# Exponential scores 34 slots behind the maxima, rows stored in another order, maximum rows issued by ScalarE

## The chip, the cores and the metric

One core of a Trainium2 chip runs the whole program, a two-layer network in fp32 on 8 x 512 tokens of width 128. The metric is the device time of one execution in microseconds. Engines: TensorE (PE, its weight loads PEld), VectorE (DVE), ScalarE (ACT), GpSimd (POOL) and SyncE (SP), which here only issues DMAs. A "q" behind an engine's name (SPq, ACTq) is that engine's queue issuing a DMA.

## The reference, cut to what matters

The change lies in layer 0, attention followed by a mixture of experts. With x of shape (8, 512, 128):

```
qkv    = x @ Wqkv.T + bqkv            # reshaped to (B, 16 heads, 512, 24), 8 dims a head
q,k,v  = split(qkv)
attn   = softmax(q @ k^T / sqrt(8))   # over 512 keys, for each of 16 heads
vals   = (attn @ v).reshape(B, S, D)  # then @ Wo.T + bo
s      = softmax(u @ centroids.T + b) # 16 experts, top 2 kept as gates g
routed = sum_e g_e * (u @ Wr_e.T + br_e);  out = u + routed + shared
```

The reshape mixes tokens and heads: a head of a batch is 32 consecutive tokens (BLK) with 16 groups of features (NJ), a sequence of 512. Softmax needs each row's maximum first. Layer 1 (a scan layer and a second mixture of experts) follows and is not touched.

## The kernel before, in words

**Blocks, tiles, units, slots.** Layer 0 works through 8 blocks (a batch of 512 tokens), each of four tiles of 128 tokens, each of 16 units (four heads times four groups of 128 rows). One Python loop over slots, `for G in SLOTS` with `k, l = divmod(G, 64)`, is written out for every engine; an engine executes in slot order whatever its lines say for that slot, in the order in which they stand. Slot G is one maximum unit (L893, `max_unit`): a matmul of 48 rows (three bf16 parts of q and k, rows 0 to 47 of the arrays QT and KT) into the PSUM pair MX, then VectorE's row maximum over 512 columns into `nmax` (L1593). LAGX slots later the same unit runs as an exponential unit (L901): the same scores with q and k in the other roles, from rows 64 to 111, plus three rows 112 to 114 that subtract the maximum, into the pair EX, then ScalarE's exponential into E (L1307). `weighted` (L926) multiplies four such units with the values into AV, from slot LAGV on.

**Maximum rows.** When the 16 units of tile t are done, GpSimd splits the negative maxima into three bf16 parts (`split_max`, L683, slot 1 of the next 16), TensorE transposes them (L967, slot 3), ScalarE copies them to nmT (L1311, slot 3), and SyncE issues four DMAs of 3 KB from nmT into rows 112 to 114 of QT (L508 to L513, slot 4). The first exponential unit of the tile waits for all four (L907). With LAGX = 26 it stands in slot 10 of those 16.

**Rows of q and k.** While block k runs, the rows of block k+1 are made: TensorE projects q and k (L984, slots 23 and 27), ScalarE adds the bias (L1330), GpSimd splits each into three bf16 parts (`split`, L657) and copies each part into the order of the other array (`reorder`, L675). SyncE stores the parts to DRAM (`store_rows`, L478) and loads them back in the layout of QT and KT (`load_rows`, L485), waiting in `load_rows` until the store has landed. There are four kinds: 0 and 1 are q and k for the maxima, 2 and 3 are the reordered q and k for the exponentials. The order before is 0, 2, 1, 3 (L515). SyncE has no other pacing than these waits, and everything it issues stands in one order, the maximum rows between the stores and the loads. Zeros for two scratch arrays are issued there too (L522).

**Experts.** The gates of block k+1 are transposed on TensorE (`gT`, L1015), copied and stored by ScalarE (L1339 to L1345), and come back broadcast to 128 partitions as `xg` in loads that ScalarE issues (`gates_in`, L1287, three buffers of two experts). GpSimd multiplies them with the input (`gated_input`, L705), and TensorE runs one expert (`expert`, L912) about every four slots (LXP).

**Outputs.** VectorE transposes AV (L1599), GpSimd divides by the row sums (L733), and TensorE turns the values (`vT`), projects them (`so`) and turns them back (`back`), all through one PSUM bank, MS, whose users take turns in the order MS_ORDER (L389), each waiting until the one before has been emptied.

Of the kernel before, what the change touches and what calls it, by code (L numbers as in the profile page):

```python
# [13 lines left out]
P = 128  # L14
# [4 lines left out]
BLK = S // HEADS  # L19
# [17 lines left out]
WIN = 64  # L37
UNITS = TILES * NU
LAGX = 26
LAGV = 31  # L40
# [21 lines left out]
def build(nc, d, out):  # L62
    ctx = ExitStack()
    with ctx:
# [322 lines left out]
        SLOTS = range(-WIN, WIN * B + 48)  # L387

        MS_ORDER = {}  # L389
        for G in SLOTS:  # L390
            k, l = divmod(G, WIN)
            for what, at, n in (("xT", 7, k + 1), ("v", V_AT[-1], k), ("lg", 15, k + 1), ("q", 23, k + 1), ("k", 27, k + 1),
                                ("vT", 31, k - 1), ("so", 39, k - 1), ("back", 43, k - 1), ("gT", 47, k + 1)):
                if l == at and 0 <= n < B:
                    MS_ORDER[what, n] = len(MS_ORDER)
            if G in (55, 59):
                MS_ORDER["taps", (G - 55) // 4] = len(MS_ORDER)
# [63 lines left out]
        def _(sp):  # L461
# [16 lines left out]
            def store_rows(K, kind):  # L478
                sp.wait_ge(split_step, 14 * K + (4, 11, 7, 14)[kind])
# [139 lines left out]
        def _(pool):  # L619
# [37 lines left out]
            def split(K, side, step):  # L657
                n = 14 * K + 7 * side + step
# [16 lines left out]
            def reorder(K, side, part):  # L675
                pool.wait_ge(split_step, 14 * K + 7 * side + 4)
# [35 lines left out]
            for G in SLOTS:  # L712
# [1296 lines left out]
```

## Time and profile before

| | us |
|---|---|
| median of 3 runs (lowest, highest) | 1204.4 (1202.54, 1212.23) |
| the profiled execution | 1202.77 |
| its span, first to last instruction | 1200.6 |
| TensorE busy | 847.7 (71% of the span) |
| VectorE busy | 690.9 (58%) |
| ScalarE busy | 548.1 (46%) |
| GpSimd busy | 538.9 (45%) |
| mean granted TensorE clock | 0.847 of full speed |

The attention stage goes from about 68 us, where the first maximum unit starts, to about 800 us. The span in 40 equal slices of 30 us, in which a digit is the busy share in tenths, shows a pattern that returns every three slices, one block:

```profile
PE   0177697597597597597597599849348755889891
```

Reading aid: in all views times are microseconds from the start of the span, mean durations of one instruction are nanoseconds where a view says ns, and "idle before" is the time that an engine stood still ahead of an instruction, with what ended it.

### The profile page before, as it was taken

Reading aid. Unit: us, or ns where it says so; the run is one execution under the profiler, and the core shown is the slowest. Engines: PE = TensorE matmul, PEld = TensorE weight load, DVE = VectorE, ACT = ScalarE, POOL = GpSimd, SP = SyncE. Lnnn points to the kernel's source line nnn. Section 1 sums busy time; section 2 is a strip of 40 time slices with the busy share of each in tenths; the row PEclk is TensorE's granted clock in tenths of the full one; section 3 lists DMA queues with packets and bytes.
Section 4 is the critical chain, followed back from the end, with each engine's and each line's share of the span. In section 5 each row is a group of like instructions: output and inputs, shape, how many; then the busy total and the mean of one; then the engine's idle time right before and its main releaser. Section 6 shows DMA issues by size and latency. Waiting matters only on the chain.

```text
span 1200.6 us, 18356 instructions
## 1 busy us (share of the span) xinstructions
PE 847.7 (71%) x6570; PEld 419.3 (35%) x6570; DVE 690.9 (58%) x1263; ACT 548.1 (46%) x1067; POOL 538.9 (45%) x621
## 2 busy tenths in 40 slices
PE   0177697597597597597597599849348755889891
PEld 0032232132132132132132133128235434677781
DVE  5735465475475475475475476244988965344337
ACT  1203454364364364454454365534236553566552
POOL 1737248248149149149149053016734686112232
PEclk9999789789799798798798699656778986799996
DMA  6565816716625626626626621010000058788432
GB/s 177 131 159 150 177 63 150 160 64 149 160 76 144 153 74 144 156 78 142 165 66 148 160 64 41 6 10 1 0 1 1 0 140 205 196 242 268 135 88 70
DMA packets 125676, 135.44 MB, mean 113 GB/s; under 512 B 23177, under 2 KB 111138, under 8 KB 123938
## 3 DMA queue, kind: packets, MB, share of 16 engines
q1 hardware_dynamic: 114082, 96.45, 34.0%
q10 hardware_dynamic: 9472, 33.82, 8.8%
q0 software_dynamic: 2048, 4.21, 1.0%
q8 instruction: 43, 0.70, 0.2%
q14 instruction: 31, 0.25, 0.1%
HBM read 97.79 MB, written 36.27 MB: 112 GB/s over the span
## 4 chain that ended last, share of the span: by engine, by line
PE 33%; DMA 25%; DVE 15%; POOL 9%; issue 9%; SPq 6%; ACT 2%; DVEq 0%; ACTq 0%; POOLq 0%
DMA qk_scratch<-parts 13%; DMA QT<-nmT 7%; PE AV L933 6%; PE MX L898 6%; DMA Tt<-k_scratch 4%; DVE nmax L1593 3%; PE FF L923 3%; POOL xs_scratch L845 3%; SPq L512 2%; SPq L482 2%; DVE U L1826 2%; PE MX L1182 2%; POOL xg L710 1%; PE MX L1081 1%; PE EX L909 1%
## 5 line engine op out<-in xcount | busy, mean ns | idle before, releaser
L1593 DVE TENSOR_REDUCE nmax<-MX 128x1 f32<-128x512 f32 x512 | 336.0, 684 | 299.9 <-PE MX L898 297.9
L1307 ACT ACTIVATE E<-EX 128x512 f32<-128x512 f32 x512 | 290.4, 597 | 327.9 <-PE EX L909 310.0
L909 PE MATMUL EX<-QT,KT 51*128 51x512 bf16 x512 | 204.7, 453 | 115.1 <-DMA QT<-nmT 111.2
L898 PE MATMUL MX<-KT,QT 48*128 48x512 bf16 x512 | 203.5, 444 | 57.5 <-DMA KT<-qk_scratch 25.3
L710 POOL TENSOR_TENSOR xg<-xg,xnT 128x512 f32<-128x512 f32 x128 | 164.6, 1295 | 13.8 <-DMA xg<-gate_scratch 13.8
L933 PE MATMUL AV<-E,vp 128*32 128x512 f32 x1024 | 160.1, 702 | 0.7 <-ACT E L1307 0.7
L923 PE MATMUL FF<-xg,w_r 64*128 64x512 f32 x256 | 141.2, 632 | 4.1 <-POOL xg L710 4.1
L924 PE MATMUL MA<-xg,w_r 64*128 64x512 f32 x256 | 142.3, 638 | 0.0
L898 PEld LDWEIGHTS MX<-KT,QT 48*128 48x128 bf16 x512 | 63.9, 146 | 220.3 <-DVE nmax L1593 141.5
L733 POOL TENSOR_TENSOR vals<-OT,rden 128x128 f32<-128x128 f32 x32 | 13.0, 406 | 284.1 <-DVE rden L1601 284.1
L909 PEld LDWEIGHTS EX<-QT,KT 51*128 51x128 bf16 x512 | 62.3, 146 | 144.1 <-DMA QT<-nmT 116.7
L1081 PE MATMUL MX<-w_cv,hR 128*128 128x256 f32 x192 | 55.8, 434 | 39.2 <-DVE vgb L1822 39.1
L680 POOL COPY parts<-parts 128x512 bf16<-128x512 bf16 x48 | 80.0, 1811 | 0.1
L861 POOL DMA_INDIRECT moe_scratch<-route_buf,row_to x32 | 31.1, 972 | 106.3 <-DVE route_buf L1896 99.0
L1081 PEld LDWEIGHTS MX<-w_cv,hR 128*128 128x128 f32 x192 | 39.8, 216 | 62.2 <-DVE ub L1817 44.8
L923 PEld LDWEIGHTS FF<-xg,w_r 64*128 64x128 f32 x256 | 51.1, 205 | 20.5 <-POOL xg L710 9.6
L814 POOL TENSOR_TENSOR kexp<-kexp,hold_ab 128x2048 f32<-128x2048 f32 x8 | 29.3, 3664 | 53.3 <-ACT kexp L1388 53.3
L924 PEld LDWEIGHTS MA<-xg,w_r 64*128 64x128 f32 x256 | 50.2, 204 | 0.3
L1446 ACT ACTIVATE Om<-pos,nea_pair 128x128 f32<-128x128 f32 x128 | 40.2, 391 | 0.0
L1826 DVE TENSOR_TENSOR U<-ub,su 128x256 f32<-128x256 f32 (+1 forms) x32 | 39.2, 1224 | 1.7 <-ACT su L1408 1.6
L933 PEld LDWEIGHTS AV<-E,vp 128*32 128x32 f32 x1024 | 21.3, 114 | 50.5 <-issue 35.4
L1599 DVE STREAM_TRANSPOSE OT<-AV 128x512 f32<-128x512 f32 x32 | 22.6, 707 | 28.0 <-PE AV L933 28.0
(285 smaller groups left out, 1436.2 us busy)
## 6 DMA issues: line engine op xcount, KB each, us to landing
xg<-gate_scratch ACTq DMA_DIRECT2D x64, 512.0 KB, 4.1
Tt<-k_scratch SPq DMA_DIRECT2D x16, 1024.0 KB, 8.2
qk_scratch<-parts SPq DMA_DIRECT2D x32, 384.0 KB, 7.9
QT<-qk_scratch SPq DMA_DIRECT2D x16, 768.0 KB, 7.8
KT<-qk_scratch SPq DMA_DIRECT2D x16, 768.0 KB, 8.1
qk_scratch<-parts SPq DMA_DIRECT2D x32, 256.0 KB, 8.0
eab<-ea_scratch SPq DMA_DIRECT2D x16, 512.0 KB
qk_scratch<-parts SPq DMA_DIRECT2D x32, 128.0 KB, 8.1
```

The costliest lines, as they stand in the source:

```text
L680: pool.tensor_copy(parts2[:, side, part, :].rearrange(to_form, q=TPB // WT, s=BLK), parts[:, side, part, :].rearrange(of_form, q=TPB // WT ...
L710: pool.tensor_tensor(x, x, xnT[K % 2][:, :], ALU.mult).then_inc(xg_ready, 1)
L898: pe.matmul(MX[n % 2][:, :], fixed(QT, 0, NROW, t, h, c), moving(KT, 0, NROW, t, h), start=True, stop=True).then_inc(mx_psum, 1)
L909: pe.matmul(EX[n % 2][:, :], fixed(KT, HALF, AROW, t, h, c), moving(QT, HALF, AROW, t, h), start=True, stop=True).then_inc(ex_psum, 1)
L923: pe.matmul(FA[:, :], w[0:HALF], x[0:HALF], start=(i == 0), stop=False)
L924: pe.matmul(FB[:, :], w[HALF:P], x[HALF:P], start=(i == 0), stop=(i == NE0)).then_inc(ff_psum, 1)
L933: mm = pe.matmul(AV[BLK * h:BLK * h + BLK, :], vp[:, t % TPB, c, h, :], E[:, c % 2, h, :], start=(c == 0), stop=(c == NC - 1), skip_group_ ...
L1081: mm = pe.matmul(CU[c % 2][:, 0:INNER], hR[m][:, at + 1 - j:at + 1 - j + P], w_cv[:, j, :], start=(j == 0), stop=(j == TAPS - 1))
L1307: act.activation(E[:, a % 2, h, :], EX[n % 2][:, :], ACT.Exp, scale=float(HD) ** -0.5).then_inc(e_ready, 1)
L1446: act.activation(Om[p][:, i, :], pos1[:, :], ACT.Exp, scale=nea_pair[:, bass.ds(CP * g + i, 1)]).then_inc(om_ready, 1)
L1593: dve.tensor_reduce(nmax[t % 2][:, :, :].rearrange("p h c -> p (h c)")[:, u:u + 1], MX[G % 2][:, :], AX.X, ALU.max, negate=True).then_inc( ...
L1826: dve.tensor_tensor(U[:, :, bass.ds(t, 1)].rearrange("p i a -> p (i a)"), ub[p][:, :], su[p][:, :], ALU.mult).then_inc(u_done, 1)
```

## The change

LAGX goes from 26 to 34 and LAGV from 31 to 39, so a tile's first exponential unit stands in slot 18 after the tile's last maximum unit instead of slot 10. The four DMAs of the maximum rows leave SyncE's program and go into ScalarE's, one in each of the slots 4 to 7, behind that slot's exponential. The four kinds of rows are split, stored and loaded in the order 0, 1, 2, 3; the last load is issued in slot 8 of the next block. What depends on the lag moves by eight slots (values, AV's transpose, the division, vT, so, back), the gates' transpose moves from slot 47 to 39, two constants of layer 1 from slots 55 and 59 to 59 and 63. Nothing is computed differently.

```diff
+STORED, LOADED = (29, 38, 47, 58), (40, 46, 57)
-LAGX = 26
-LAGV = 31
+LAGX = 34
+LAGV = 39
-        SLOTS = range(-WIN, WIN * B + 48)
+        SLOTS = range(-WIN, WIN * B + 60)
-                                ("vT", 31, k - 1), ("so", 39, k - 1), ("back", 43, k - 1), ("gT", 47, k + 1)):
+                                ("gT", 39, k + 1), ("vT", 43, k - 1), ("so", 47, k - 1), ("back", 55, k - 1)):
...
             def store_rows(K, kind):
-                sp.wait_ge(split_step, 14 * K + (4, 11, 7, 14)[kind])
+                sp.wait_ge(split_step, 14 * K + (4, 8, 11, 14)[kind])
...
             for G in SLOTS:
                 k, l = divmod(G, WIN)
-                t = TPB * k + l // NU - 1
-                if l % NU == 4 and 0 <= t < TILES:
-                    sp.wait_ge(ms_emptied, filled("nm", t))
-                    for h in range(NH):
-                        x0 = P * (t % RTL) + BLK * h
-                        sp.dma_start(ring(QT, NMROW, AROW, t // RTL)[:, :, x0:x0 + BLK],
-                                     nmT[12 * h:12 * h + 12, :]).then_inc(nm_rows, 16)
                 if 0 <= k + 1 < B:
-                    for kind, stored, loaded in ((0, 29, 33), (2, 35, 38), (1, 41, 43), (3, 46, 49)):
-                        if l == stored:
-                            store_rows(k + 1, kind)
-                        if l == loaded:
-                            load_rows(k + 1, kind)
+                    if l in STORED:
+                        store_rows(k + 1, STORED.index(l))
+                    if l in LOADED:
+                        load_rows(k + 1, LOADED.index(l))
+                if 0 <= k < B and l == 8:
+                    load_rows(k, 3)
...
-                if now and l == 14:
+                if now and l == 22:
                     pool.wait_ge(ms_emptied, filled("v", k))
...
-                if now and l == 29:
+                if now and l == 37:
                     values(TPB * k + TPB - 1)
-                if l % NU == 13 and 0 <= t - 1 < TILES:
-                    u = t - 1
+                if l % NU == 5 and 0 <= t - 2 < TILES:
+                    u = t - 2
...
-                if nxt and l in (29, 30, 31):
-                    reorder(k + 1, 0, l - 29)
-                if nxt and l in (34, 35, 37, 39):
-                    split(k + 1, 1, (34, 35, 37, 39).index(l))
-                if nxt and l in (42, 43, 44):
-                    reorder(k + 1, 1, l - 42)
+                if nxt and l in (30, 31, 32, 35):
+                    split(k + 1, 1, (30, 31, 32, 35).index(l))
+                if nxt and l in (40, 42, 44):
+                    reorder(k + 1, 0, (40, 42, 44).index(l))
+                if nxt and l in (47, 51, 54):
+                    reorder(k + 1, 1, (47, 51, 54).index(l))
...
                 if l % NU == 3 and 0 <= t < TILES:
                     wait(act, nm_rows, NH * 16 * t)
                     emptied("nm", t, nmT[:, :], MSb[0:3 * NU, 0:P])
+                if l % NU in (4, 5, 6, 7) and 0 <= t < TILES:
+                    h = l % NU - 4
+                    if h == 0:
+                        act.wait_ge(ms_emptied, filled("nm", t))
+                    x0 = P * (t % RTL) + BLK * h
+                    act.dma_start(ring(QT, NMROW, AROW, t // RTL)[:, :, x0:x0 + BLK],
+                                   nmT[12 * h:12 * h + 12, :]).then_inc(nm_rows, 16)
...
-                if was and l == 32:
+                if was and l == 44:
                     emptied("vT", k - 1, valsT[:, :], MS[:, :])
-                if nxt and l == 48:
+                if nxt and l == 40:
                     if k >= 1:
                         act.wait_ge(gate_stored, 16 * k)
                     emptied("gT", k + 1, gT[(k + 1) % 2][0:NE0 + 2, :], MS[0:NE0 + 2, :])
-                if nxt and l == 49:
+                if nxt and l == 41:
                     act.wait_ge(ms_emptied, filled("gT", k + 1))
...
-                t = TPB * k + l // NU - 2
-                if l % NU == 12 and 0 <= t < TILES:
+                t = TPB * k + l // NU - 3
+                if l % NU == 4 and 0 <= t < TILES:
                     dve.wait_ge(av_psum, NC * t + NC)
```

The rest of the diff puts the same slots into TensorE's and VectorE's programs (vT 31 to 43, so 39 to 47, back 43 to 55, gT 47 to 39, and VectorE's reads of them one slot later each), and the new numbers of `split_step` into the waits of GpSimd and ScalarE.

## Rows read from the trace of the kernel before

**Rows 1.** Waits, whole span: waiting engine, line, releaser: us, times, longest.
```profile
PE EX L909 <- DMA QT<-nmT: 111.2, 16, 13.1
```

**Rows 2.** Chain of work that ended last: start, us, what.
```profile
497.38 7.54 DMA QT<-nmT
```

**Rows 3.** Windows, all engines: length, busy us by engine (count), granted clock, DMA, GB/s.
```profile
423.50:512.00 88.50, 67.15 (x494) 23.68 (x496) 49.50 (x97) 42.70 (x81) 44.41 (x59) 0.85 0.52 126
```

**Rows 4.** TensorE's waits, 423.5 to 512 us.
```profile
PE EX L909 <- DMA QT<-nmT: 15.6, 2, 11.8
PE MX L898 <- DVE nmax L1593: 4.2, 5, 1.4
```

**Rows 5.** Timeline of SyncE: start, us, queue, line, what, count.
```profile
466.00 3.02 SPq L512 DMA_DIRECT2D QT<-nmT  x4
...
485.73 2.35 SPq L482 DMA_DIRECT2D qk_scratch<-parts  x3
494.71 0.32 SPq L493 DMA_DIRECT2D KT<-qk_scratch  x1
495.07 3.01 SPq L512 DMA_DIRECT2D QT<-nmT  x4
```

**Rows 6.** Timeline of TensorE, exponential scores before and behind the waits.
```profile
475.02 0.64 PE L909 MATMUL EX<-QT,KT 51*128 51x512 bf16 x1 [3.73 <-DMA QT<-nmT]
...
485.67 0.38 PE L909 MATMUL EX<-QT,KT 51*128 51x512 bf16 x1
...
504.96 0.64 PE L909 MATMUL EX<-QT,KT 51*128 51x512 bf16 x1 [11.82 <-DMA QT<-nmT]
```

**Rows 7.** Timeline of ScalarE, the two copies of maximum rows.
```profile
465.18 0.26 ACT L1285 COPY nmT<-MB 48x128 bf16<-48x128 bf16 x1 [1.53 <-PE MB L967]
...
488.38 0.26 ACT L1285 COPY nmT<-MB 48x128 bf16<-48x128 bf16 x1 [0.59 <-PE MB L967]
```

**Rows 8.** Windows, maximum units alone (L898): length, PE, PEld (counts), clock, DMA, GB/s.
```profile
157.10:691.40 534.30, 150.27 (x384) 47.51 (x384) 0.85 0.51 125
691.40:755.60 64.20, 24.45 (x64) 8.15 (x64) 0.97 0.17 51
436.60:470.90 34.30, 10.68 (x30) 3.80 (x31) 1.00 0.46 118
```

**Rows 9.** Groups by line, 423.5 to 512 us: busy us, mean ns, idle before.
```profile
L987 PE MATMUL MB<-xnT,w_qk 128*128 128x512 f32 x4 | 2.3, 645 | 0.0
...
L981 PE MATMUL MB<-cent,xnT 128*128 128x16 f32 x8 | 1.0, 261 | 0.0
...
L973 PE MATMUL MB<-ident,xn 128*128 128x128 f32 x4 | 0.7, 287 | 0.0
...
L1019 PE MATMUL MB<-ident,g 128*18 128x128 f32 x4 | 0.6, 274 | 0.0
```

**Rows 10.** Timeline of ScalarE around one load of gated inputs.
```profile
435.39 0.60 ACT L1307 ACTIVATE E<-EX 128x512 f32<-128x512 f32 x1 [0.45 <-PE EX L909]
435.40 0.33 ACTq L1294 DMA_DIRECT2D xg<-gate_scratch  x1
436.15 0.60 ACT L1307 ACTIVATE E<-EX 128x512 f32<-128x512 f32 x1 [0.16 <-PE EX L909]
```

**Rows 11.** Lines L512 and L1294: ns min/median/max, first and last start; landing of L1294.
```profile
L512 SPq DMA_DIRECT2D QT<-nmT x128: 706/708/1524, 93.2 to 763.9; - x128
...
L1294 ACTq DMA_DIRECT2D xg<-gate_scratch x64: 326/326/759, 61.7 to 726.5; - x64
...
DMA to landing us min/median/max: 3.3/4.1/11.4
```

**Rows 12.** Window of the exponential units behind the last maximum unit (L909 alone).
```profile
760.70:782.00 21.30, 10.93 (x20) 2.41 (x20) 0.50 0.01 2
```

**Rows 13.** Timelines of TensorE and GpSimd at the start.
```profile
67.96 0.61 PE L898 MATMUL MX<-KT,QT 48*128 48x512 bf16 x1 [25.26 <-DMA KT<-qk_scratch]
...
70.66 2.48 POOL L710 TENSOR_TENSOR xg<-xg,xnT 128x512 f32<-128x512 f32 x2 [13.76 <-DMA xg<-gate_scratch]
```

More of the change, by code:

```diff
@@ L392, in build @@
             for what, at, n in (("xT", 7, k + 1), ("v", V_AT[-1], k), ("lg", 15, k + 1), ("q", 23, k + 1), ("k", 27, k + 1),
-                                ("vT", 31, k - 1), ("so", 39, k - 1), ("back", 43, k - 1), ("gT", 47, k + 1)):
+                                ("gT", 39, k + 1), ("vT", 43, k - 1), ("so", 47, k - 1), ("back", 55, k - 1)):
                 if l == at and 0 <= n < B:
                     MS_ORDER[what, n] = len(MS_ORDER)
-            if G in (55, 59):
-                MS_ORDER["taps", (G - 55) // 4] = len(MS_ORDER)
+            if G in (59, 63):
+                MS_ORDER["taps", (G - 59) // 4] = len(MS_ORDER)
             if l % NU == 3 and 0 <= TPB * k + l // NU - 1 < TILES:
@@ L657, in split @@
             def split(K, side, step):
-                n = 14 * K + 7 * side + step
+                n = 14 * K + 4 * side + step
                 f, (h, m, lo) = qs[side], (parts[:, side, part, :] for part in ((0, 1, 2), (2, 1, 0))[side])
@@ L675, in reorder @@
             def reorder(K, side, part):
-                pool.wait_ge(split_step, 14 * K + 7 * side + 4)
+                pool.wait_ge(split_step, 14 * K + 4 * side + 4)
                 if K and part == 0:
@@ L988, in _ @@
                                   stop=True).then_inc(ms_filled, 1)
-                if was and l == 31:
+                if nxt and l == 39:
+                    pe.wait_ge(ms_emptied, filled("gT", k + 1) - 1)
+                    pe.wait_ge(g18_ready, k + 2)
+                    for c in range(TPB):
+                        mm = pe.transpose(MS[0:NE0 + 2, P * c:P * c + P], g18[:, c, :], ident[:, :])
+                    mm.then_inc(ms_filled, 1)
+                if was and l == 43:
                     pe.wait_ge(ms_emptied, filled("vT", k - 1) - 1)
@@ L995, in _ @@
                     mm.then_inc(ms_filled, 1)
-                if was and l == 39:
+                if was and l == 47:
                     pe.wait_ge(ms_emptied, filled("so", k - 1) - 1)
@@ L999, in _ @@
                     pe.matmul(MS[:, :], w_o[:, :], valsT[:, :], start=True, stop=True).then_inc(ms_filled, 1)
-                if was and l == 43:
+                if was and l == 55:
                     pe.wait_ge(ms_emptied, filled("so", k - 1))
@@ L1004, in _ @@
                     mm.then_inc(ms_filled, 1)
-                if G == 55:
+                if G == 59:
                     pe.wait_ge(pool1, N_POOL1)
@@ L1011, in _ @@
                     mm.then_inc(ms_filled, 1)
-                if G == 59:
+                if G == 63:
                     pe.wait_ge(ms_emptied, filled("taps", 1) - 1)
                     pe.matmul(MS[:, 0:INNER], valid[:, 2, :], bias_rows[:, :], start=True, stop=True).then_inc(ms_filled, 1)
-                if nxt and l == 47:
-                    pe.wait_ge(ms_emptied, filled("gT", k + 1) - 1)
-                    pe.wait_ge(g18_ready, k + 2)
-                    for c in range(TPB):
-                        mm = pe.transpose(MS[0:NE0 + 2, P * c:P * c + P], g18[:, c, :], ident[:, :])
-                    mm.then_inc(ms_filled, 1)
             XN, LG_PS = (MA, AV), (MB, FF)
@@ L1324, in _ @@
                         act.wait_ge(ms_filled, filled(what, k + 1))
-                        wait(act, split_step, 14 * k + (4, 11)[side])
+                        wait(act, split_step, 14 * k + (4, 8)[side])
                         to, of = qs[side][:, :], MS[:, :]
@@ L1631, in _ @@
                     dve.tensor_tensor(cb_pair[:, :], cb_pair[:, :], a128[:, :], ALU.mult).then_inc(pair_ready, 1)
-                if G == 55:
+                if G == 59:
                     dve.wait_ge(ms_filled, filled("taps", 0))
                     dve.tensor_copy(b_u[:, 0:2, :].rearrange("p a i -> p (a i)"), MS[:, :]).then_inc(ms_emptied, 1)
-                if G == 59:
+                if G == 63:
                     dve.wait_ge(ms_filled, filled("taps", 1))
@@ L1650, in _ @@
                     dve.scalar_tensor_tensor(sg[:, :], th[:, :], 1.0, fA[:, :], ALU.add, ALU.mult).then_inc(sg_ready, 1)
-                if was and l == 40:
+                if was and l == 48:
                     dve.wait_ge(ms_filled, filled("so", k - 1))
@@ L1654, in _ @@
                     dve.scalar_tensor_tensor(zT[:, :], MS[:, :], b_o[:, 0:1], sg[:, :], ALU.add, ALU.mult).then_inc(ms_emptied, 1)
-                if was and l == 44:
+                if was and l == 56:
                     dve.wait_ge(ms_filled, filled("back", k - 1))
@@ L1659, in _ @@
                                       x_all[:, rows, :], ALU.add).then_inc(ms_emptied, 1)
-                if was and l == 45:
+                if was and l == 57:
                     dve.wait_ge(ms_emptied, filled("back", k - 1))
```

## The prediction, made blind

> **What bounds the kernel now.** I went from totals to one wait. The list of waits over the whole span has one entry on TensorE that is not work: the exponential scores wait for the maximum rows, 111.2 us in 16 waits [rows 1]. The chain of work that ended last runs through that same transfer [rows 2], so TensorE's idle time there is the kernel's time. It all lies in the attention stage.
>
> One block of 64 slots in the middle, 423.5 to 512 us, shows the balance [rows 3]: of 88.5 us TensorE is busy 67.2, VectorE 49.5, GpSimd 44.4, ScalarE 42.7. TensorE is the limit and even it has 21 us of holes. Its waits in that block [rows 4] are two for the maximum rows, 15.6 us together, and 4.2 us for VectorE's maxima.
>
> Where the two come from shows on SyncE's queue against ScalarE's copies. The first copy of rows ends at 465.44 and its four issues start at 466.00, little late [rows 5, 7]. The second ends at 488.64 [rows 7], but SyncE has just issued a store (485.73) and waits for its landing before it may issue the load at 494.71; only then, at 495.07, come the maximum rows [rows 5]. That is 6.4 us of queueing, 3.0 us of issue, and 6.9 us until TensorE goes on at 504.96 [rows 6], since on SyncE's ring the rows also lie behind that load. With a lag of 26 slots the rows have six slots from issue to use, about 6 us: the first tile misses it by 3.7 us, the second by 11.8.
>
> A second cost follows each stall. Right behind it the same matmul takes 0.64 us where it took 0.38 before [rows 6]: TensorE is at 1.2 instead of 2.4 GHz for some microseconds.
>
> **What a block takes without these waits.** The trace has nearly such a block: the last one, which prepares no rows, so that SyncE's queue is free. Its 64 maximum units take 64.2 us, where six full blocks take 534.3, or 89.05 each [rows 8]. What it lacks of TensorE's work is the next block's: projections 2.3, router logits 1.0, transposes 0.7 and 0.6, together 4.6 us [rows 9]. That makes 68.8. About 1.7 come off for its start at the low clock and a last short wait (an estimate), 67.1; that is the lower end. The upper end is the full-work warm stretch: 30 units in 34.3 us [rows 8], 1.143 us each, 73.2 a block. I take 70, nearer to the whole block than to the stretch, since that stretch holds the densest side work.
>
> **The change part by part.**
> - *Lag 34 instead of 26.* From issue in slots 4 to 7 after a tile to first use in slot 18 there are 14 slots, 15 us at 1.09 us a slot, and 11 from the last issue, 12 us. The worst delay seen without the queueing, landing 6.9 us after the last issue [rows 5, 6], fits. Both stalls go, and the slow clock behind them. Blocks 1 to 6: 6 x (89.05 - 70) = -114. Block 0 has the rest of the rows' wait, 111.2 - 6 x 15.6, or 17, which I count as -17. Block 7: -1.
> - *Price of the lag.* Eight more exponential units run after the last maximum unit. There 20 units took 21.3 us at a granted clock of 0.50, the lower level [rows 12]: 8 x 1.065 = +8.5. At the start the first eight slots lose an exponential matmul but stay paced by VectorE and the experts: 0. The later output steps (vT, so, back) follow the last unit as a chain after it, as now: 0.
> - *The 128 issues on ScalarE.* On SyncE one takes 0.71 us, at most 1.52 [rows 11]. The nearest row on ScalarE is the load of gated inputs, 0.33 us: it starts at 435.40 with the exponential of 435.39, and the next exponential starts at 436.15 after only 0.16 us of waiting for its scores [rows 10]. So an issue runs beside the 0.60 us of the exponential ahead of it, and of 0.71 us 0.11 sticks out. One issue a slot needs 0.75 us of a slot of 1.09. Lower end 0; upper end all 128 x 0.71 = 91 us on the path. I take 0 beyond the 70, by that row. If the cover goes (slots that also hold a gated-input load, or the copy of q), TensorE waits for exponentials.
> - *Order of rows: q, k, then the reordered q, k.* SyncE still waits for a landing between a store and its load, but nobody's maximum rows are queued behind it any more. K for the maxima is loaded in slot 46 and needed in slot 64, 18 slots or 19 us, against landings of 8 to 9 us: hidden. The exponential's K rows, loaded in slot 8 of the next block, are needed in slot 34: hidden. On GpSimd three reorderings move behind the second split, so the split of the maxima in slot 33 has no more work ahead of it than now. 0.
> - *First block.* Its first maximum unit waits 25.3 us for K rows [rows 13], and they would now come up to 9 us earlier. But the first expert, five slots on, needs gated inputs that land at 70.66 [rows 13], by a path (router, gates, ScalarE's first loads) that does not move. Bounds -9 and 0; I take 0.
> - *Gate rows stored eight slots earlier, MS's order, transposes and normalised values in other slots.* Each keeps its distance to its producer or gains; the 2 us that ScalarE waits for gate rows lie inside the second stall. Gated inputs land in 4.1 us, at most 11.4 [rows 11], against at least 10 slots. 0.
>
> **Sum.** -114 - 17 - 1 + 8.5 = -124 against the profiled execution's 1202.8 us (span 1200.6): **1079 us**. The median of the runs, 1204.4, stands 1.6 us higher, inside what the runs scatter. With 67.1 a block it is 1059, with 73.2 about 1100.
>
> **Rivals.**
> - *Issues on ScalarE become the pace.* For it: four issues a tile in consecutive slots, two of these with a gated-input load as well, and ScalarE's stream is in order. Against it: 42.7 us of 88.5 busy [rows 3] and the overlap above [rows 10]. With half of the 91 us on the path, 1079 + 45 = 1124. The sign is a large TensorE wait for exponentials.
> - *The rows are still late.* They share the DMA engines with everything else. 6.9 us behind the last issue, plus 4.1 for a gated-input load ahead on the same ring [rows 11], is 11.0 of the 12 us there are. The same bytes in 70 instead of 89 us would stretch that to 14, 2 us late, at two tiles of seven blocks: 28 us, and as much as half of that again for the clock, 1079 + 42 = 1121. Against it: the large loads and these loads rarely meet.
> - *Slower.* If an issue on ScalarE cost the longest time seen on SyncE, 1.52 us, and nothing hid it, since an issue held the exponential behind it and the pair of score buffers then stalled TensorE: 128 x 1.52 = 195, or 1274 us. It turns to a loss from (1203 - 1079) / 128 = 0.97 us an issue on the path. Against it: 0.71 is the usual time, and all would have to be exposed.
>
> The second rival is also what a rule of the Trainium skill would have (DMA: Bandwidth & Descriptors, Issuing engines are not separate DMA queues): transfers started from other engines run on the same 16 DMA engines, and moving an issue saves only the sequencer's time. By that rule alone the transfer time stays and the issue is all that is saved; the sum would then hold only with the longer lag. The trace agrees as far as it goes, in that 6.9 of the 16 us are spent after the issue [rows 5, 6], but the 6.4 us ahead of it are a wait in SyncE's program, which does move.
>
> **How the numbers follow.** Forecast (1059 to 1100) 0.76; ScalarE as the pace 0.10; rows still late 0.08; slower 0.03; some other stall that eats the gain 0.03, split between no change and a small gain. Two runs of this kernel can be told apart from about 1% (12 us) on. Faster by over 1%: 0.76 + 0.10 + 0.08 + 0.01 = 0.95; within 1% 0.02; slower 0.03. The range goes from 1055 (the lower block and part of the first block's gain) to 1120, which leaves out the slower half of the first two rivals and the rest, about 0.17 with the low side.
>
> **What would show it.** Right: the wait of the exponential scores for the maximum rows falls from 111 us to under 10; full blocks of about 70 us with TensorE busy over 90% and at the full clock; a tail of 34 units instead of 26; ScalarE's issues near 0.7 us beside exponentials. Wrong: new TensorE waits for exponentials in slots 4 to 8 of a tile, maximum rows that land over 12 us after issue, waits for gated inputs, or a block of 75 us and more with the clock at its lower level.

## The result, and the profile after

The changed kernel takes **1069.8 us** (median of 4 runs, 1065.7 to 1081.6) against 1204.1 for the kernel before on the same chip: a ratio of 0.889, 95% interval 0.881 to 0.897. The profiled execution of it took 1071.6 us, its span is 1069.4. The forecast was 1079, from 1055 to 1120.

What the prediction looked for first is gone. Where 111.2 us stood [rows 1], the waits of the whole span (waiting engine, line, releaser: us, times, longest) have no entry for maximum rows, and the view of the tile nmT, which lists who waited for what is copied into it or sent from it, ends in an empty list. The waits:

```profile
PE MX L893 <- DVE nmax L1595: 36.5, 67, 0.9
...
PE MX L893 <- DVE w_sh L1629: 16.3, 1, 16.3
...
PE FF L918 <- POOL xg L705: 11.5, 11, 8.1
```

The view of the tile (ns min/median/max, first and last start):

```profile
L1312 ACTq DMA_DIRECT2D QT<-nmT x128: 737/738/1371, 89.3 to 620.2; - x128
...
who waited for it (us, times):
busy tenths in 40 slices 0000000000000000000000000000000000000000
```

The windows of the changed kernel, of blocks 1 to 6, of block 7, of most of the tail and of one full block (length, busy us of PE, PEld, DVE, ACT, POOL with counts, granted clock, DMA share, GB/s):

```profile
135.50:551.60 416.10, 375.80 (x2929) 140.03 (x2929) 293.72 (x577) 257.99 (x482) 267.53 (x351) 0.99 0.67 161
551.60:617.50 65.90, 59.65 (x486) 22.19 (x483) 48.61 (x82) 41.91 (x77) 27.89 (x44) 1.00 0.32 86
617.50:647.30 29.80, 27.30 (x85) 4.73 (x84) 1.68 (x4) 15.60 (x29) 0.82 (x2) 0.54 0.01 1
345.00:413.90 68.90, 62.26 (x494) 23.30 (x491) 48.91 (x96) 43.18 (x81) 44.98 (x60) 1.00 0.67 164
```

A full block is 68.9 us where it was 88.5 [rows 3]. TensorE is busy 62.3 of them (90%) at the full granted clock, 1.00 of 2.4 GHz where it was 0.85, and the same work takes it 4.9 us less. Blocks 1 to 6 together, 534.3 us before [rows 8], are 416.1. Behind the last maximum unit the clock is granted at 0.54 again, near its lower level of 1.2 GHz.

The issues on ScalarE look as the prediction read them off the gated-input load [rows 10]. In ScalarE's timeline each starts with the exponential of its slot, and the next exponential waits for its scores, not for the queue:

```profile
417.73 0.60 ACT L1302 ACTIVATE E<-EX 128x512 f32<-128x512 f32 x1
417.73 0.76 ACTq L1312 DMA_DIRECT2D QT<-nmT  x1
418.54 0.60 ACT L1302 ACTIVATE E<-EX 128x512 f32<-128x512 f32 x1 [0.21 <-PE EX L904]
418.56 0.74 ACTq L1312 DMA_DIRECT2D QT<-nmT  x1
```

They are not quite free for ScalarE elsewhere: its idle time marked "issue" (nothing in the profile that it waits for) is 11.0 us in 44 pieces of at most 0.5, where it was 0.2. TensorE does not feel it: it waits 5.1 us for exponentials, none over 0.6, and 5.8 us in e_lag_order below, where SyncE issues.

One stall is new, at the start. The first maximum unit begins at 58.25 instead of 67.96 [rows 13], now behind VectorE's `w_sh`, and five slots later the first expert waits for its gated inputs:

```profile
58.25 0.61 PE L893 MATMUL MX<-KT,QT 48*128 48x512 bf16 x1 [16.35 <-DVE w_sh L1629]
...
71.58 1.22 PE L918 MATMUL FF<-xg,w_r 64*128 64x512 f32 x1 [8.13 <-POOL xg L705]
```

The span split at the first maximum unit of each block, at the last maximum unit and at the last exponential unit, for every kernel of this study (us, worked out from the start times of these units in each profiled execution; "rows" is TensorE's whole wait for maximum rows). "Lag", "issue" and "order" are the three parts of the change: exponentials 26 or 34 slots behind, maximum rows issued by SyncE or ScalarE, old or new order of the rows of q and k.

| kernel | lag, issue, order | start | block 0 | blocks 1-6 | block 7 | tail | rest | rows |
|---|---|---|---|---|---|---|---|---|
| before | 26, SP, old | 68.0 | 89.2 | 534.3 | 63.7 | 27.4 | 418.1 | 111.2 |
| after | 34, ACT, new | 58.2 | 77.3 | 416.1 | 61.2 | 34.6 | 422.1 | 0 |
| e_lag | 34, SP, old | 68.3 | 73.5 | 482.7 | 67.7 | 32.0 | 421.6 | 33.3 |
| e_issue | 26, ACT, old | 68.3 | 82.5 | 472.5 | 63.7 | 27.7 | 420.8 | 45.0 |
| e_order | 26, SP, new | 58.3 | 74.2 | 431.0 | 62.8 | 28.7 | 420.0 | 1.3 |
| e_lag_order | 34, SP, new | 58.3 | 74.8 | 420.6 | 61.2 | 28.1 | 424.5 | 0 |
| e_lag_issue | 34, ACT, old | 67.9 | 80.1 | 448.7 | 62.2 | 34.9 | 423.5 | 0 |
| e_issue_order | 26, ACT, new | 58.2 | 82.6 | 469.1 | 66.2 | 27.7 | 427.8 | 44.3 |
| e_spacing | 26, SP, old, loads later | 65.5 | 82.8 | 464.9 | 63.2 | 27.4 | 420.0 | 26.8 |
| e_lag_issue_spread | 34, ACT, old, k copies apart | 69.0 | 76.2 | 435.3 | 61.2 | 37.3 | 422.5 | 0 |
| e_issue_order_gated | 26, ACT, new, load held back | 58.3 | 83.5 | 467.3 | 71.2 | 28.9 | 421.4 | 34.3 |
| e_prologue | after, other start-up | 59.9 | 67.1 | 416.3 | 61.2 | 34.4 | 420.6 | 0 |
| e_order_prologue | 26, SP, new, other start-up | 60.5 | 71.1 | 436.2 | 63.9 | 27.4 | 421.9 | 2.5 |
| e_lag30_prologue | 30, ACT, new, other start-up | 60.1 | 83.5 | 421.7 | 66.5 | 30.1 | 419.0 | 7.7 |

Of the 131 us that the span became shorter, 118 lie in blocks 1 to 6, 22 ahead of them and 2.5 in block 7; the tail gives 7 back and the rest 4.

The experiments ran in three groups with the kernel before run beside each: 1211.4 us (median of 7) for e_lag, e_issue, e_order and e_lag_order; 1210.4 for e_spacing, e_lag_issue, e_issue_order and e_prologue; 1203.3 for the other four. Ratios and gains are against these. Executions of one kernel differed by up to 2%, so a time from one run is good to about that.

### The profile page after: what moved, and what is told of

The parts are those of the page before. It is cut to its first block, busy times and chain, and to the rows that moved or that the text cites. A ratio compares the mean times of both kernels' runs of the same rounds, so it can differ in the third digit from the quotient of the medians.

```text
span 1069.4 us, 18356 instructions
## 1 busy us (share of the span) xinstructions
PE 818.6 (77%) x6570; PEld 416.3 (39%) x6570; DVE 683.1 (64%) x1263; ACT 553.1 (52%) x1067; POOL 542.1 (51%) x621
## 4 chain that ended last, share of the span: by engine, by line
PE 40%; DVE 25%; POOL 12%; issue 11%; DMA 7%; ACT 3%; SPq 1%; ACTq 0%; DVEq 0%; POOLq 0%
PE AV L928 8%; PE MX L893 8%; DVE nmax L1595 7%; DMA Tt<-k_scratch 4%; PE FF L918 4%; POOL xg L705 3%; POOL xs_scratch L840 3%; DVE U L1828 2%; PE MX L1177 2%; DVE OT L1601 2%; POOL qs L662 2%; PE MX L1239 1%; PE MX L1076 1%; DVE KT L1554 1%; PE MB L937 1%
## 5 line engine op out<-in xcount | busy, mean ns | idle before, releaser
L1302 ACT ACTIVATE E<-EX 128x512 f32<-128x512 f32 x512 | 296.7, 598 | 191.4 <-PE EX L904 176.3
L893 PE MATMUL MX<-KT,QT 48*128 48x512 bf16 x512 | 193.8, 417 | 57.3 <-DVE nmax L1595 36.5
L904 PE MATMUL EX<-QT,KT 51*128 51x512 bf16 x512 | 197.1, 424 | 5.1 <-ACT E L1302 5.1
L928 PE MATMUL AV<-E,vp 128*32 128x512 f32 x1024 | 145.0, 640 | 0.7 <-ACT E L1302 0.7
L918 PE MATMUL FF<-xg,w_r 64*128 64x512 f32 x256 | 136.0, 611 | 11.5 <-POOL xg L705 11.5
L919 PE MATMUL MA<-xg,w_r 64*128 64x512 f32 x256 | 136.6, 614 | 0.0
L675 POOL COPY parts<-parts 128x512 bf16<-128x512 bf16 x48 | 83.6, 1763 | 0.0
L683 POOL CAST nm<-nmax 128x16 bf16<-128x16 f32 x32 | 8.3, 258 | 122.6 <-DVE nmax L1595 122.6
L918 PEld LDWEIGHTS FF<-xg,w_r 64*128 64x128 f32 x256 | 48.8, 196 | 24.7 <-POOL xg L705 17.0
```

What stands on the lines that cost most here:

```text
L675: pool.tensor_copy(parts2[:, side, part, :].rearrange(to_form, q=TPB // WT, s=BLK), parts[:, side, part, :].rearrange(of_form, q=TPB // WT ...
L893: pe.matmul(MX[n % 2][:, :], fixed(QT, 0, NROW, t, h, c), moving(KT, 0, NROW, t, h), start=True, stop=True).then_inc(mx_psum, 1)
L904: pe.matmul(EX[n % 2][:, :], fixed(KT, HALF, AROW, t, h, c), moving(QT, HALF, AROW, t, h), start=True, stop=True).then_inc(ex_psum, 1)
L918: pe.matmul(FA[:, :], w[0:HALF], x[0:HALF], start=(i == 0), stop=False)
L919: pe.matmul(FB[:, :], w[HALF:P], x[HALF:P], start=(i == 0), stop=(i == NE0)).then_inc(ff_psum, 1)
L928: mm = pe.matmul(AV[BLK * h:BLK * h + BLK, :], vp[:, t % TPB, c, h, :], E[:, c % 2, h, :], start=(c == 0), stop=(c == NC - 1), skip_group_ ...
```

## The experiments

### One part of the change at a time

**e_lag** makes the lag 34 and moves what hangs on it; SyncE still issues the maximum rows, and the rows keep the old order.

```
-LAGX = 26                 +LAGX = 34
-LAGV = 31                 +LAGV = 39
...
```

> The lag alone: LAGX 34 with everything that follows from it, but the rows in the old order 0, 2, 1, 3 and the maximum rows issued by SyncE as before. Theory (short lag plus queueing in SyncE's program): the first late tile of a block misses by 3.7 us and is covered by eight more slots (8.7 us); the second misses by 11.8 and keeps about 3 us, with some slow clock behind it. About 4.5 us a block over the changed kernel and 1 us at the start: 1103 us, 1090 to 1115. Rival A (only the lag matters): 1071 us, as the changed kernel, and no wait for maximum rows. Rival B (only the queue matters): waits for maximum rows stay near 100 us, 1180 or more.

One run: 1148.0 us, slower than the 1090 to 1115 expected and between the theory and rival B. The wait for maximum rows fell to 33.3 us, not to nothing. SyncE's timeline shows why. ScalarE's copy of the rows ended at 531.39; SyncE had issued a store at 530.28 and stood waiting for its landing until it could issue the load at 539.76, so that the rows were issued 8.7 us after their copy, behind that load on the same ring, and TensorE went on at 550.51 (timeline):

```profile
530.28 2.21 SPq L482 DMA_DIRECT2D qk_scratch<-parts  x3
539.76 0.32 SPq L493 DMA_DIRECT2D KT<-qk_scratch  x1
540.13 3.01 SPq L512 DMA_DIRECT2D QT<-nmT  x4
...
550.51 0.64 PE L909 MATMUL EX<-QT,KT 51*128 51x512 bf16 x1 [5.61 <-DMA QT<-nmT]
```

That is the stall of [rows 5, 6] eight slots later. A second wait, for gated inputs, has appeared beside it in the waits of this kernel:

```profile
PE EX L909 <- DMA QT<-nmT: 33.3, 6, 6.4
...
PE FF L923 <- POOL xg L710: 21.6, 21, 3.0
```

**e_issue** moves only the 128 issues from SyncE to ScalarE, by the same lines as in the change.

> The issue alone: ScalarE issues the maximum rows, one in each of slots 4 to 7, with lag 26 and the old order. Theory: the 6.4 us of queueing go, but only 2 to 3 slots (about 2.5 us) are left from the last issue to the first use, so each tile waits 0 to 4 us for landing, four tiles a block, with slow clock behind some: 1117 us, 1080 to 1150. Rival A (only the lag matters): the waits stay, 1190 to 1205. Rival B (only the queue matters): the waits fall under 10 us, 1062 us, since the tail has 26 units and not 34.

One run: 1137.6 us, with 45.0 us of waits for maximum rows in 21 pieces, none over 4.9. Leaving SyncE's program gets rid of the queueing but not of the late landing at a lag of 26.

**e_order** takes only the order of the rows, on SyncE and GpSimd (the edit in short):

```
-for kind, stored, loaded in ((0,29,33), (2,35,38), (1,41,43), (3,46,49)):
+STORED, LOADED = (29, 38, 47, 58), (40, 46, 57)       # and kind 3 in slot 8 of the next block
...
-reorder q in 29, 30, 31; split k in 34, 35, 37, 39; reorder k in 42, 43, 44
+split k in 30, 31, 32, 35; reorder q in 40, 42, 44; reorder k in 47, 51, 54
```

> The order alone: rows split, stored and loaded as 0, 1, 2, 3 with lag 26 and SyncE issuing the maximum rows. Theory: in this order SyncE's program reaches slots 36 and 52 without standing in a landing wait, so the queueing goes there too, but the rows still lie on its ring behind the load of K and the second store: one stall of 5 to 8 us a block stays, 1140 us, 1110 to 1170. Rival (the order does nothing for the maximum rows): 1195 to 1205, the 111 us of waits unchanged. First maximum unit about 10 us earlier, and as much of that lost again on the first expert.

One run: **1077.1 us**, where 1110 to 1170 was expected, with 1.3 us of waits for maximum rows, at the old lag and with SyncE issuing. The part that the prediction costed at nothing takes off, by itself, as much as the whole change (134 us against 1211.4). SyncE's timeline:

```profile
404.16 1.50 SPq L483 DMA_DIRECT2D qk_scratch<-parts  x3
414.08 3.01 SPq L513 DMA_DIRECT2D QT<-nmT  x4
417.19 0.38 SPq L497 DMA_DIRECT2D QT<-qk_scratch  x1
417.62 1.78 SPq L483 DMA_DIRECT2D qk_scratch<-parts  x3
```

ScalarE's copy ended at 414.06 and the rows were issued at 414.08: SyncE was not in a wait, since the load of a store that was issued slots ago stands behind the maximum rows in its program, not ahead of them. And that load (768 KB, at 417.19) starts only when the rows are already on the ring. The DMA packets of the trace agree: the four DMAs move 192 packets of 64 bytes, and the last of these ended 0.8 us after the last issue, with the load right behind it.

### One part of the change taken back

**e_lag_order** is the changed kernel with the issues left on SyncE; **e_lag_issue** is it with the old order; **e_issue_order** is it with lag 26. Their edits are those above, reversed.

> The changed kernel with the maximum rows issued by SyncE again (lag 34, new order). Theory: with the new order the issue in slot 4 is not held up, and 14 slots cover a landing of 7 to 9 us behind loads on the ring: 1070 us, within 6 us of the changed kernel, no wait for maximum rows; ScalarE's issue is then not what the gain came from. Rival (the issue on ScalarE is needed): waits for maximum rows of 20 us or more in all, 1095 us or more. If instead ScalarE's issues cost time that the changed kernel pays, this one is faster, 1060 us.

Four runs: 1074.2 us (1069.6 to 1081.0), ratio 0.891 (0.884 to 0.898), no wait for maximum rows. Against 0.889 (0.881 to 0.897) the issuer makes no difference that can be measured once lag and order are there.

> The changed kernel with the old order of rows (lag 34, ScalarE issues). New theory: the maximum rows no longer pass through SyncE's program, and 14 slots cover their transit: no wait for them, blocks of 69 us, 1072 us (1066 to 1082), the first maximum unit at 68 us. Rival (the old order costs by itself, in K rows that come late for the next block's maxima or in the DMA engines): 1090 us or more, with another wait in its place.

One run: 1119.4 us, the rival's side. No wait for maximum rows is left here, and still blocks 1 to 6 take 448.7 us instead of 416.1 and the start 9.7 more. GpSimd's timeline shows what stands in the way: the three reorderings of k run one behind the other, and the gated inputs queued behind them come late for TensorE.

```profile
421.08 6.78 POOL L673 COPY parts<-parts 128x512 bf16<-128x512 bf16 x3
427.48 2.51 POOL L703 TENSOR_TENSOR xg<-xg,xnT 128x512 f32<-128x512 f32 x2
...
428.82 1.22 PE L916 MATMUL FF<-xg,w_r 64*128 64x512 f32 x1 [2.45 <-POOL xg L703]
```

Behind that wait the expert's matmul takes 1.22 us where the clock at its upper level gives 0.59. In the slow kernel before this hardly showed: TensorE waited only 4.1 us in all for gated inputs, as it was standing elsewhere.

> The change without the lag (26): new order, ScalarE issues. New theory: from the last issue in slot 7 to slot 10 there are only about 2.5 us, so some tiles wait up to 2 us for landing; against that the tail is 8.5 us shorter: 1070 us (1058 to 1085), 10 to 30 us of waits for maximum rows. If those waits are under 5 us, 1061 us, and the lag is pure cost. If they are over 40 us, as with the issue alone (45 us), 1095 us or more.

Four runs: 1126.4 us (1122.1 to 1133.9), ratio 0.928 (0.925 to 0.931): 49 us *slower* than the one run of the same kernel with the issues on SyncE. In slot 58 of each of the blocks 1 to 6 TensorE stands still for some 5 to 6 us. The timeline at one of these places:

```profile
438.26 0.32 SPq L497 DMA_DIRECT2D QT<-qk_scratch  x1
438.78 0.74 ACTq L1312 DMA_DIRECT2D QT<-nmT  x1
439.56 1.42 SPq L483 DMA_DIRECT2D qk_scratch<-parts  x3
...
446.70 0.64 PE L904 MATMUL EX<-QT,KT 51*128 51x512 bf16 x1 [5.87 <-DMA QT<-nmT]
```

The last of the four issues, over at 439.52, falls between SyncE's 768 KB load and its store. Its rows are used 7.2 us later, about when a load of that size from 438.26 would have landed (8.6 us is the median on this kernel's page). On SyncE the program put the rows ahead of the load; on ScalarE's own queue nothing does. In the packets, the last of the rows ended 5.0 to 6.0 us after the last issue in these six blocks, where it was 0.8 in the same places of e_order.

### Why: three places looked at by themselves

**e_spacing** keeps the old sequence of kinds and everything on GpSimd, but puts each load 9 to 11 slots behind its store, so that SyncE stands in fewer waits for a landing.

```
-((0, 29, 33), (2, 35, 38), (1, 41, 43), (3, 46, 49))
+((0, 29, 40), (2, 35, 46), (1, 41, 50), (3, 47, 57))
```

> The kernel before with nothing but the places of SyncE's stores and loads in its program changed: old order 0, 2, 1, 3, old lag, SyncE issues the maximum rows, but each load stands 9 to 11 slots behind its store instead of 2 to 4. New theory (what the order of rows changed is that SyncE no longer stands in a landing wait when the maximum rows are due): the waits for maximum rows fall from 111 us to under 15 us and the time to 1070 to 1090 us. Rival (it is the sequence that matters: q and k split and stored first, GpSimd's reorderings later): 1180 us or more, waits near 100 us.

One run: 1126.1 us. The waits for maximum rows fell from 111.2 to 26.8, so the distance between store and load is three quarters of that wait. The time fell by about as much, 84 us against 1210.4, but not to the 1070 to 1090 that was expected: 26.8 us of the wait are left, and 18.6 us of waits for gated inputs have appeared (4.1 before), as in e_lag and e_lag_issue, the other kernels with the old GpSimd sequence and rows that come earlier.

**e_lag_issue_spread** is e_lag_issue with GpSimd's three reorderings of k apart.

```
-if nxt and l in (42, 43, 44):
+if nxt and l in (47, 51, 54):
```

> Lag 34, ScalarE's issue, the old order of rows (this gave 1119 us with 21 us of TensorE waits for gated inputs), with one edit: GpSimd's three reorderings of k stand in slots 47, 51 and 54 instead of 42, 43 and 44, as in the change. Theory (three reorderings of 2.2 us in a row hold the gated input queued behind them, and the slow clock follows): the waits for gated inputs fall to under 8 us, full blocks from 75 to 69 to 71, time 1075 to 1090. Rival (the old order costs through its DMAs, or through the five other GpSimd steps that stay packed): 1105 or more.

One run: 1103.7 us, between theory and rival. The waits for gated inputs fell from 21.0 to 4.2 us as expected, and blocks 5 and 6 take 70.0 and 70.5. Blocks 2 to 4 stay at 72.5 to 75.3, since another wait, marked "issue", has turned up in the waits:

```profile
PE MX L891 <- issue: 6.9, 3, 3.5
...
PE FF L916 <- POOL xg L703: 4.2, 15, 0.5
```

So the bunched copies are one cause, shown; of the 32.6 us in blocks 1 to 6 by which e_lag_issue lies behind the changed kernel they explain 13.4.

**e_issue_order_gated** is e_issue_order with one wait more on SyncE: the load of slot 57, and the store behind it, go out only after the maximum rows issued ahead of them have landed.

```
 if l in LOADED:
+    if k >= 0 and l == 57:
+        sp.wait_ge(nm_rows, NH * 16 * (TPB * k + 3))
     load_rows(k + 1, LOADED.index(l))
```

> Lag 26, maximum rows issued by ScalarE, the new order of rows (this gave 1126 us with a stall of 5.5 to 6 us in slot 58 of each block), and one added wait: SyncE issues the exponential's Q load of slot 57, and the store behind it, only after the maximum rows of slots 52 to 55 have landed. Theory (the rows share the DMA engines with that 768 KB load): the rows land about 4 us after their last issue instead of 7, the stall in slot 58 falls to 2 us or less, TensorE's wait for maximum rows from 44 to under 20 us, time 1075 to 1095. Rival (ScalarE's issues are late by themselves, one to a slot, and land in their own time): stalls unchanged, 1120 or more.

One run: 1132.9 us, a time on the rival's side, but for another reason. The place changed, not the time. The stall in slot 58 is gone from every block (0.5 us to the next maximum unit instead of 5.5 to 6.4): with the load held back, the last packet of these rows ended 0.8 us after the last issue instead of 5.0 to 6.0. But now there is one in slot 10 of six of the seven blocks that follow. With the store held back, the load that waits for it (at 458.92) and the zeros (459.29) meet the next tile's rows, which ScalarE issues from 457.63 to 460.86 (timeline):

```profile
445.51 0.32 SPq L497 DMA_DIRECT2D QT<-qk_scratch  x1
...
458.92 0.32 SPq L494 DMA_DIRECT2D KT<-qk_scratch  x1
459.29 0.72 SPq L503 DMA_DIRECT2D xs_scratch<-zeros  x1
...
460.12 0.74 ACTq L1314 DMA_DIRECT2D QT<-nmT  x1
...
469.43 0.64 PE L906 MATMUL EX<-QT,KT 51*128 51x512 bf16 x1 [5.93 <-DMA QT<-nmT]
```

The DMAs issued in this stretch, 458 to 470 us (KB each, median us to landing):

```profile
KT<-qk_scratch SPq DMA_DIRECT2D x1, 768.0 KB, 8.7
xs_scratch<-zeros SPq DMA_DIRECT2D x1, 256.0 KB, 9.9
```

The zeros land at 459.29 + 9.9 = 469.2, and TensorE goes on at 469.43. The stall went where the large transfer went, and without it the same issues land in 0.8 us, so the rival, that ScalarE's issues are late by themselves, falls. This is the rule of the Trainium skill (DMA: Bandwidth & Descriptors, Issuing engines are not separate DMA queues) that transfers started by different engines run on the same 16 DMA engines and interleave; the trace agrees, with 8.6 us from the end of the last 3 KB issue to its use beside such a load.

### What could be better than both

**e_prologue** is the changed kernel with another order at the start: ScalarE's square roots and VectorE's statistics of the other tokens go behind `w_sh` and the first gated-input loads.

```
-if G == -WIN + 40:          # rsqrt_of(1, TPB, TILES) on ScalarE
+if G == -WIN + 56:
...
+if G == -WIN + 55:
+    for i in range(3):
+        gates_in(0, i)
...                          # VectorE: row_stats(1, ...) behind w_sh instead of ahead of it
```

> The changed kernel with a shorter way to the first expert: ScalarE's work for later blocks (the second set of row scales and the exponentials of layer 1's constants) moves behind the first three loads of gated inputs, and VectorE makes the shared experts' weight before the second set of row statistics. The changed kernel waits 16.3 us for that weight before its first maximum unit at 58.25 us, then 8.1 us for gated inputs. Theory (these two chains now bound the start): first unit at 54 to 56 us, no wait for gated inputs over 2 us, 10 us less: 1060 us (1055 to 1064 against 1069.8). Rival (the loads of gated inputs collide with the loads of rows, or the moved statistics hold up block 1): no gain, 1067 us or more.

Four runs: **1065.2 us** (1061.6 to 1073.8), ratio 0.881 (0.877 to 0.886), between theory and rival and the lowest median of all. The first maximum unit came at 59.86, later than expected, since it now waits for K rows, but the long wait for gated inputs is gone and block 1 starts at 126.98 instead of 135.54. In TensorE's timeline:

```profile
59.86 0.62 PE L893 MATMUL MX<-KT,QT 48*128 48x512 bf16 x1 [17.94 <-DMA KT<-qk_scratch]
```

The waits of its whole span still have 3.3 us for gated inputs, none longer than 0.5:

```profile
PE FF L918 <- POOL xg L705: 3.3, 10, 0.5
```

Its interval overlaps that of the changed kernel, so it is not shown to be faster. Nor can the 8.6 us ahead of block 1 be put down to the start-up alone. The matmuls of the maximum units run slowly at first, 0.63 us where they take 0.38 to 0.43 later. Here that ended at 72.8 us, 13 us behind the first unit. In the next two kernels, which start in the same way, it ended 24 and 40 us behind it, and block 1 starts at 131.55 and 143.62. What decides this the runs do not show.

**e_order_prologue** is e_order with that start, **e_lag30_prologue** is e_prologue with lag 30.

> The order of rows alone (lag 26, SyncE issues the maximum rows; 1077 us) with the start-up of the other experiment (first maximum unit no longer behind ScalarE's and GpSimd's constants). Theory (the order is enough, the lag only adds a tail of 8 units): start-up saves 6 to 9, so 1062 to 1072, level with the changed kernel with that start-up (1065), the shorter tail given back by some of the rows' lateness. Rival (at the full pace lag 26 is too short): new waits for maximum rows of 10 us and more, 1080 or above.

Four runs: 1087.4 us (1077.2 to 1099.0), ratio 0.901 (0.891 to 0.911). Neither theory nor rival: maximum rows cost only 2.5 us, and blocks 5 and 6 take 69.6 and 69.5, but blocks 2 to 4 take 77.0, 74.4 and 73.5, against 69.2, 68.9 and 69.8 in e_prologue. So e_order's one run of 1077 was not the whole story. With the new order the kernels of lag 34 are 10 to 20 us shorter in blocks 1 to 6 (420.6 against 431.0, 416.3 against 436.2), in another way than predicted (in the second pair the issuer differs too): the others have stalls marked "issue", which are the last section's subject.

> The changed kernel with lag 30 instead of 34 and the reordered start-up (1065 us with lag 34). Theory: the tail is four units or 4.3 us shorter, and ScalarE's rows, which land 7 us after their last issue, still have 7 slots or 7.5 us: 1060 to 1064. Rival: the last row set of each block, beside the Q load, comes just too late (7 stalls of 1 to 2 us and the slow clock behind them): 1070 to 1085.

Four runs: 1076.9 us (1069.2 to 1083.2), ratio 0.893 (0.886 to 0.899), the rival's side. The tail is 4.3 us shorter, as expected, but the rows come just too late in five places of the waits, where they are used 7.6 to 8.7 us after their last issue:

```profile
PE EX L904 <- DMA QT<-nmT: 7.7, 5, 3.2
```

With lag 30, seven slots of 1.08 us, 7.5 us, lie between the last issue and the first use, less than the 8.6 us measured beside a large load; with lag 34 it is eleven, 11.9 us. These waits are not the whole loss in the profile, though. Blocks 1 to 6 are 5.4 us longer than e_prologue's and block 7 is 5.3, but block 0 is 16.4 us longer, of which the waits are only 3.2; there the slow matmuls lasted until 99.8 us. The intervals of the two kernels just touch, so what lag 30 costs beside lag 34 is not settled.

## Why the prediction came out, and which step did not

- **Bound and size of a block: held.** The wait went to nothing (under 10 us was named), full blocks take 68.9 us where 70 was taken, TensorE is 90% busy at the full granted clock. Blocks 1 to 6 gave -118.2 against -114. Reading the block without waits off the last block [rows 8, 9] gave 68.8, and that it came so near is in part luck. In the changed kernel a full block takes 7.7 us more than the last one (68.9 against 61.2), not 4.6, and the last block of the kernel before still held 2.5 us that went.
- **"Lag 34 instead of 26 ... Both stalls go": failed as a cause.** With lag 34 alone 33.3 us of the wait stay. The 6.9 us from the last issue to TensorE [rows 5, 6] was put against the slots there are "without the queueing", but the step itself leaves the queueing in SyncE's program as it is, and there it measured 8.7 us. With ScalarE's issue added the wait is gone, as the text argued (e_lag_issue, 0), but blocks 1 to 6 still take 448.7 us where the sum has 420. The lag is needed for ScalarE's issues, which cost 44 to 45 us of waits without it. With SyncE's issues and the new order it isn't needed for the rows at all.
- **"Order of rows ... 0": failed.** The text saw that nobody's rows are queued behind a landing "any more" and put that down to ScalarE's issue. The order does the same by itself, since a load 8 to 14 slots behind its store finds it landed, and it keeps the rows ahead of the load on one ring. It also takes GpSimd's copies apart. Alone it brings 1077 (one run); taken away from the change it costs some 45 to 50 us (1119.4, one run, against 1069.8), which leaves a time at the very top of the range. That the sum came out this well was luck: it put 131 us on the rows' wait going, whichever part removed it, and the part that it priced at nothing was in the change as well. "The split of the maxima has no more work ahead of it than now" looked at the maxima, where the gated inputs were the ones waiting.
- **Issues on ScalarE, 0: held.** 0.74 to 0.76 us each, beside the exponential, and no measurable difference against SyncE's issue with the rest of the change. The first rival (they become the pace) falls: ScalarE's 11 us of idle time marked "issue" do not reach TensorE, which waits 5.1 us for exponentials against 5.8 with SyncE issuing.
- **"The rows are still late": wrong here, right in mechanism.** At lag 34 nobody waits. At 26 and 30 the shared DMA engines decide, with up to 8.7 us from the last issue to the use beside a large load, where the rival had worked with 11 to 14 of 12.
- **Tail, +8.5: nearly held.** The tail is 7.2 us longer and block 7 2.5 shorter (-1 was taken). In e_lag_order the same 34 units took 28.1 us, as the clock was granted at 0.87 over them instead of 0.60, so what eight units cost in the tail hangs on the clock.
- **First block, 0, and block 0, -17: together -21.6.** The first unit came 9.7 us earlier, about the lower bound, and the first expert gave 8.1 of it back by the path that was named.
- **Rest, 0: +4.0.** No cause is needed: over the kernels of the table this stage, the same in all, takes 418.1 to 427.8.

The three parts overlap: against the 1211.4 measured beside them they bring alone 63 us (lag), 74 (issue) and 134 (order) by one run each, 272 together, while the change brings 134. Two parts that each remove the same wait are not worth two waits.

## What to carry to other kernels

In a queue's program, put each load several slots behind the store that it waits for, and the small transfer that an engine needs next ahead of the large one that it doesn't: the new order, which does both and takes GpSimd's copies apart, was worth 134 us here, a longer lag alone 63 and another issuing engine alone 74 (one run each). Moving a small transfer to a second queue frees it from the program's waits but not from the large transfers on the same DMA engines; plan the distance to its use by the time it takes beside such a transfer (here up to 8.7 us). After a bound has been removed, look at what was bunched under its cover (here GpSimd's copies), and judge an edit's parts by adding each alone *and* by taking each away.

## What the runs showed of the hardware

**TensorE standing still behind an instruction packet.** Twelve stalls of 0.9 to 4.3 us in the attention stage of five of these kernels are marked "issue", with nothing in the profile that they wait for. Eleven of them ended 1.2 to 1.4 us after a packet of 16,384 bytes on the instruction queue q8 had ended; in ten of these TensorE was among the small matmuls of the values and the router. In e_order_prologue the packet ran from 220.40 to 221.61 and TensorE went on at 222.82. The timeline of TensorE:

```profile
218.25 0.38 PE L944 MATMUL MB<-w_v,xnT 128*32 128x32 f32 x20
222.82 0.43 PE L944 MATMUL MB<-w_v,xnT 128*32 128x32 f32 x12 [4.19 <-issue]
223.18 0.64 PE L900 MATMUL MX<-KT,QT 48*128 48x512 bf16 x1
```

The DMA queues from 219 to 224 us (packets, MB, share of 16 engines):

```profile
q10 hardware_dynamic: 140, 0.51, 29.5%
q1 hardware_dynamic: 257, 0.12, 11.6%
q8 instruction: 1, 0.02, 1.5%
```

Behind the stall the same matmul takes 0.64 us instead of 0.43, so the block lost 7.5 us in all (76.95 against 69.5). The Trainium skill (Runtime: NRT & Kernel Launch, Instruction fetch mechanics) says that an engine streams its instructions in blocks of 16 KiB over a DMA queue of its own and that crossing a block's end is mostly hidden. The size agrees, and so does "mostly": each of these kernels has 31 such packets in its attention stage and at most three such stalls. The link is argued from times that fall together: no run took the fetch or the loads beside it away, and whether lag 34 avoids these stalls by more than where the block ends happen to fall is open. Neither the changed kernel nor e_prologue has one of that length, and blocks 2 to 4 make 17 of the 20 us between e_prologue and e_order_prologue.

**VectorE beside GpSimd.** At the start of the changed kernel an operation on 128 x 28 elements takes VectorE 5.81 us, while GpSimd multiplies and copies; the next one of its kind takes 0.19 (timeline):

```profile
50.21 5.81 DVE L1577 TENSOR_TENSOR nt<-rstd 128x28 f32<-128x28 f32 x1 [1.83 <-ACT rstd L1262]
50.39 1.79 POOL L650 TENSOR_TENSOR w_cv<-w_cv,cw_b 128x768 f32<-128x768 f32 x1
52.13 4.44 POOL L675 COPY parts<-parts 128x512 bf16<-128x512 bf16 x2
56.05 0.19 DVE L1578 TENSOR_TENSOR nt<-nt,var 128x28 f32<-128x28 f32 x1
```

It spans GpSimd's two pieces to within 0.6 us at either end, and it held `w_sh` and with it the first maximum unit of the changed kernel. In the kernel before, the same operation (L1575) took 2.46 us, from 54.48 to 56.94, beside two shorter pieces of GpSimd's that ended at 56.90. That GpSimd causes it is inferred from such coincidences; no run took GpSimd's work away.
